# Interleaving the early stages of two halves in smaller pieces, on four engines

**Profile.** How to read it: one execution, slowest core, us unless ns; L and a number is a source line. 1 busy time by engine, 2 the same in 40 slices (tenths; PEclk the granted TensorE clock), 3 DMA queues, 4 the chain that set the end, 5 groups by cost and what they waited for, 6 DMA issues and landing times.

```text
span 238.8 us, 3646 instructions
## 1 busy us (share of the span) xinstructions
PE 225.1 (94%) x1478; PEld 183.2 (77%) x1482; DVE 85.1 (36%) x141; ACT 101.4 (42%) x169; POOL 119.4 (50%) x93
## 2 busy tenths in 40 slices
PE   7699985999969799999999999999999999999995
PEld 2487864978757688888888888888888888888895
DVE  4799675499445622112112200020422222230211
ACT  2476489863683324536525300040545444341000
POOL 1009357803693029999999550044227777444000
PEclk9999997799979999999999999999999999999999
DMA  6962200420002000220601000004011100000021
GB/s 185 421 262 59 78 0 4 125 77 3 0 3 66 0 0 4 66 82 9 194 12 44 34 0 3 0 0 132 0 44 47 45 0 0 3 0 1 34 101 44
DMA packets 5345, 13.02 MB, mean 55 GB/s; under 512 B 720, under 2 KB 1360, under 8 KB 5072
## 3 DMA queue, kind: packets, MB, share of 16 engines
q1 hardware_dynamic: 4896, 11.72, 15.7%
q10 hardware_dynamic: 432, 1.07, 1.3%
HBM read 11.73 MB, written 1.05 MB: 54 GB/s over the span
## 4 chain that ended last, share of the span: by engine, by line
PE 83%; ACT 5%; DVE 5%; DMA 3%; issue 1%; POOL 1%; SPq 1%
PE bank L399 25%; PE bank L401 25%; PE bank L403 25%; DMA raw<-w_stream 3%; PE bank L472 2%; ACT k_x L644 2%; PE bank L498 2%; ACT k_x L667 1%; DVE row_sum L878 1%; PE bank L452 1%; POOL k_x L1070 1%; PE bank L421 1%; PE bank L453 1%; PE bank L454 1%; DVE aux_lo L938 1%
## 5 line engine op out<-in xcount | busy, mean ns | idle before, releaser
L1077 POOL TENSOR_TENSOR h_lo<-tmp_b,h_hi 128x512 fp32r<-128x512 f32 x32 | 40.8, 1292 | 35.2 <-ACT h_hi L692 35.2
L399 PE MATMUL bank<-act_hi,w_hi 128*128 128x512 f32 x152 | 52.9, 397 | 2.2 <-DVE act_lo L915 1.5
L401 PE MATMUL bank<-act_lo,w_hi 128*128 128x512 f32 x152 | 52.5, 394 | 0.0
L403 PE MATMUL bank<-act_hi,w_lo 128*128 128x512 f32 x152 | 52.3, 394 | 0.0
L945 DVE TENSOR_TENSOR tmp_b<-bank,tmp_a 128x512 f32<-128x512 f32 x32 | 21.0, 688 | 82.4 <-PE bank L403 55.5
L1039 POOL TENSOR_TENSOR w_lo<-raw,w_hi 128x512 fp32r<-128x512 f32 (+3 forms) x22 | 35.3, 1616 | 8.8 <-ACT w_hi L626 8.8
L399 PEld LDWEIGHTS bank<-act_hi,w_hi 128*128 128x128 f32 x152 | 28.9, 190 | 10.0 <-issue 3.6
L403 PEld LDWEIGHTS bank<-act_hi,w_lo 128*128 128x128 f32 x152 | 28.9, 190 | 6.2
L401 PEld LDWEIGHTS bank<-act_lo,w_hi 128*128 128x128 f32 x152 | 28.8, 190 | 5.8
L692 ACT ACTIVATE h_hi<-tmp_b 128x512 fp32r<-128x512 f32 x32 | 19.7, 632 | 26.6 <-DVE tmp_b L945 26.5
L703 ACT ACTIVATE tmp_a<-bank 128x512 f32<-128x512 f32 x32 | 17.9, 595 | 25.9 <-PE bank L403 25.8
(11 more groups left out here) (85 smaller groups left out, 254.1 us busy)
## 6 DMA issues: line engine op xcount, KB each, us to landing
raw<-w_stream SPq DMA_DIRECT2D x13, 256.0 KB, 2.9
raw<-w_stream SPq DMA_DIRECT2D x8, 384.0 KB, 3.4
raw<-w_stream SPq DMA_DIRECT2D x3, 512.0 KB, 3.5
k_x<-x_slots ACTq DMA_DIRECT2D x2, 512.0 KB, 6.8
tmp_b<-w_t SPq DMA_DIRECT2D x1, 1024.0 KB, 9.2
resid<-x_feat SPq DMA_DIRECT2D x1, 1024.0 KB, 10.9
out_feat<-tmp_b SPq DMA_DIRECT2D x3, 256.0 KB, 2.1
out_feat<-tmp_b SPq DMA_DIRECT2D x2, 128.0 KB, 1.8
```

The source lines that it names most:

```text
L399: pe.matmul(ps[:, :], w[0], x_hi, start=start, stop=False)
L401: pe.matmul(ps[:, :], w[0], x_lo, start=False, stop=False)
L403: last.append(pe.matmul(ps[:, :], w[1], x_hi, start=False, stop=stop))
L1077: pool.tensor_tensor(lo, tmp_b[:, n % 4, :], f32(hi), ALU.subtract).then_inc(prod_split, 1)
```

**Timings so far.**

| | before |
|---|---|
| time, median of 3 (range) | 240.66 us (240.15 to 241.68) |
| profiled execution, its time / its span | 240.56 us / 238.8 us |
| busy: TensorE, VectorE, ScalarE, GpSimd | 225.1, 85.1, 101.4, 119.4 us |
| chain that ended last, TensorE's share | 83% |
| mean granted TensorE clock (1 is full) | 0.979 |
| TensorE busy and clock, 30 to 40 us | 6.70 us, 0.92 |
| the same, 40 to 50 us | 10.00 us, 0.74 |
| the same, 60 to 70 us | 7.43 us, 0.95 |
| the same, 70 to 80 us | 8.47 us, 0.88 |
| the same, 100 to 140 us | 40.00 us, 1.00 |

**Task.**

```python
def reference(x, itok, fside, cond_w, W_qkv, b_qkv, W_out, b_out,
              Wg, Wu, Wd, Ag, Bg, Au, Bu, Ad, Bd, W1, W2, W3):
    xc = einsum('bct,bcd->bdt', x, cond_w[itok]) + fside[itok][:, :, None]
    q, k, v = split(xc @ W_qkv + b_qkv, 3)               # 16 heads of 16
    att = softmax(where(causal, q @ k.T / 16, -inf))
    x = x + (att @ v) @ W_out + b_out
    lora = lambda x, W, A, B: x @ W + (x @ A[itok]) @ B[itok]
    h = silu(lora(x, Wg, Ag, Bg)) * lora(x, Wu, Au, Bu)
    y = lora(h, Wd, Ad, Bd)
    hidden = fwht(silu(y @ W1.T) * (y @ W3.T))           # length 1024
    return x + hidden @ W2.T
```

**Change tried.** The early stages are cut into single tiles: one conditioned tile, one query or key tile, one value group, one fold piece, and the output projection and adapters by contraction chunk. The gate/up product of a tile is cut in two: the part on the features, and the part on the adapters (`gate_up_adapters`). The four engines' lists are written anew from these pieces, mixing the halves, the PSUM banks are given out by a new explicit plan, and five gate/up tiles of half 0 run alone instead of four. The lists after the paired gate/up tiles are unchanged. In the second half of the extract (ScalarE's list, then VectorE's) only the new lines are shown; the old ones are in the kernel above.

```diff
-ALONE = 4
+ALONE = 5
...
+EARLY_BANKS = [
+    ("xc", 0, 0, 0), ("xc", 0, 1, 1), ("xc", 1, 0, 2), ("xc", 1, 1, 3), ("q", 0, 0, 4),
+    ("k", 0, 0, 5), ("fold", 0, 0, 6), ("k", 0, 1, 7), ("q", 0, 1, 0), ("s", 0, 0, 1),
...
-PRODUCTS = ([("z", 0, a) for a in range(2)] + GATED[:ALONE - 1] + [("z", 1, a) for a in range(2)]
-            + GATED[ALONE - 1:2 * HC] + [("zd", s, 0) for s in range(HALVES)] + GATED[2 * HC:])
+PRODUCTS = ([("z", 0, a) for a in range(2)] + GATED[:ALONE] + [("z", 1, a) for a in range(2)]
+            + GATED[ALONE:2 * HC] + [("zd", s, 0) for s in range(HALVES)] + GATED[2 * HC:])
...
+            def project(s, c, *ms):
+
                 w = weights(W_OUT)
+                pe.wait_ge(y_split, DC * s + c + 1)
+                for m in ms:
+                    ps = claim("o", s, m) if c == 0 else tile("o", s, m)
+                    last = both([ps], unit(w, m * DC + c), rows(aux_hi, aux_lo, c, [s]), c == 0, c == DC - 1)
+                    if c == DC - 1:
...
+            def gate_up(m, *ss):
+
+                w = weights(W_GU + m)
+                for a, name in enumerate(("gate", "up")):
+                    tiles = [claim(name, s, m) for s in ss]
                     for c in range(DC):
+                        pe.wait_ge(x1_split, DC * ss[-1] + c + 1)
+                        both(tiles, unit(w, a * (DC + 1) + c), rows(act_hi, act_lo, c, ss), c == 0, False)
+
+            def gate_up_adapters(m, *ss):
 
                 w = weights(W_GU + m)
                 for a, name in enumerate(("gate", "up")):
                     pe.wait_ge(z_split, 2 * ss[-1] + 2)
+                    last = both([tile(name, s, m) for s in ss], unit(w, a * (DC + 1) + DC),
+                                rows(aux_hi, aux_lo, a, ss), False, True)
                     for s, ins in zip(ss, last):
                         full(ins, name, s, m)
...
-            conditioned(0)
-            qk(0)
-            conditioned(1)
+            conditioned(0, 0)
+            conditioned_bias(0, 0)
+            conditioned(0, 1)
+            conditioned_bias(0, 1)
+            conditioned(1, 0)
+            conditioned(1, 1)
+            conditioned_bias(1, 0)
+            conditioned_bias(1, 1)
+            query(0, 0)
+            key(0, 0)
+            fold(0)
+            key(0, 1)
+            query(0, 1)
             scores(0, 0)
-            v(0)
+            key(1, 0)
             scores(0, 1)
-            qk(1)
+            query(1, 0)
+            key(1, 1)
+            v(0, 0)
             scores(1, 0)
+            fold(1)
+            v(0, 1)
+            query(1, 1)
+            values(0, 0)
+            v(1, 0)
             scores(1, 1)
-            values(0, 0)
             values(0, 1)
-            v(1)
-            project(0)
-            fold()
-            adapters_in(0)
+            fold(2)
+            project(0, 0, 0, 1)
+            v(1, 1)
+            project(0, 1, 0)
+            project(0, 1, 1)
+            fold(3)
+            values(1, 0)
+            adapters_in(0, 0, 0, 1)
+            adapters_in(0, 1, 0)
             gate_up(0, 0)
+            adapters_in(0, 1, 1)
             gate_up(1, 0)
-            values(1, 0)
+            gate_up_adapters(0, 0)
+            gate_up(2, 0)
+            gate_up_adapters(1, 0)
             values(1, 1)
-            gate_up(2, 0)
-            project(1)
-            adapters_in(1)
+            gate_up_adapters(2, 0)
+            project(1, 0, 0, 1)
             gate_up(3, 0)
-            for m in range(ALONE):
+            project(1, 1, 0)
+            gate_up_adapters(3, 0)
+            project(1, 1, 1)
+            gate_up(4, 0)
+            adapters_in(1, 0, 0, 1)
+            gate_up_adapters(4, 0)
+            adapters_in(1, 1, 0)
+            gate_up(0, 1)
+            adapters_in(1, 1, 1)
+            gate_up(1, 1)
+            gate_up_adapters(0, 1)
+            gate_up(2, 1)
+            gate_up_adapters(1, 1)
+            gate_up_adapters(2, 1)
+            for m in range(3, ALONE):
                 gate_up(m, 1)
+                gate_up_adapters(m, 1)
             for m in range(ALONE, HC):
                 gate_up(m, 0, 1)
+                gate_up_adapters(m, 0, 1)
 
...
+            split_weights(W_Q)
+            split_weights(W_K)
+            conditioned_hi(0, 0)
+            fold_raw_hi(0, 1, 2)
+            conditioned_hi(0, 1)
+            fold_raw_hi(3)
+            conditioned_hi(1, 0)
+            split_weights(W_V)
+            conditioned_hi(1, 1)
+            split_weights(W_OUT)
             queries(0, 0)
             keys(0, 0, 0, 1)
+            evacuate_fold(0)
+            keys(0, 1, 0, 1)
+            split_weights(W_A)
             queries(0, 1)
+            split_weights(W_GU)
+            exps(0, 0)
+            keys(1, 0, 0, 1)
+            exps(0, 1)
+            keys(1, 0, 2, 3)
             exps(0, 2)
             queries(1, 0)
+            keys(1, 1, 0, 1)
+            spread_slots(0, 0)
             exps(0, 3)
+            evacuate_v(0, 0)
+            spread_slots(0, 1)
+            keys(1, 1, 2, 3)
+            evacuate_v(0, 1)
+            spread_slots(0, 2)
+            evacuate_fold(1)
+            exps(1, 0)
+            even_heads(0, 0)
             queries(1, 1)
+            even_heads(0, 1)
+            spread_slots(0, 3)
+            exps(1, 1)
+            attention_hi(0, 0)
+            evacuate_v(1, 0)
+            spread_slots(1, 0)
+            even_heads(0, 2, 3)
+            evacuate_fold(2)
+            attention_hi(0, 1)
+            spread_slots(1, 1)
+            evacuate_v(1, 1)
             split_weights(W_GU + 1)
+            residual_hi(0, 0)
+            exps(1, 2)
+            residual_hi(0, 1)
             split_weights(W_GU + 2)
+            even_heads(1, 0)
+            evacuate_fold(3)
+            even_heads(1, 1)
+            split_weights(W_GU + 3)
+            exps(1, 3)
+            adapters_hi(0, 0)
+            adapters_hi(0, 1)
+            attention_hi(1, 0)
+            spread_slots(1, 2)
+            split_weights(W_GU + 4)
             gate(0, 0)
+            spread_slots(1, 3)
+            split_weights(W_GU + 5)
             hidden_hi(0, 0)
             gate(0, 1)
+            even_heads(1, 2)
             hidden_hi(0, 1)
+            even_heads(1, 3)
             gate(0, 2)
...
+            condition_product(0)
+            condition_sum(0)
+            condition_blocks(0)
             condition_bias(0)
+            condition_product(1)
+            condition_sum(1)
+            condition_blocks(1)
+            condition_bias(1)
             weights_lo(W_Q)
+            conditioned_lo(0, 0)
+            conditioned_lo(0, 1)
             weights_lo(W_K)
+            constants()
             weights_lo(W_V)
+            conditioned_lo(1, 0)
+            conditioned_lo(1, 1)
+            keys(0, 0, 2, 3)
+            keys(0, 1, 2, 3)
+            maxima(0, 0)
+            less_maxima(0, 0)
+            maxima(0, 1)
+            sums(0, 0)
+            less_maxima(0, 1)
+            inverses(0, 0)
             maxima(0, 2)
             less_maxima(0, 2)
             maxima(0, 3)
+            sums(0, 1, 2)
             inverses(0, 1)
             turn(0, 0)
             inverses(0, 2)
+            less_maxima(0, 3)
+            turn(0, 1)
             sums(0, 3)
             inverses(0, 3)
+            maxima(1, 0, 1)
             turn(0, 2)
+            less_maxima(1, 0)
             turn(0, 3)
             less_maxima(1, 1)
+            sums(1, 0)
+            inverses(1, 0)
+            odd_heads(0, 0, 1)
+            turn(1, 0)
+            sums(1, 1)
+            attention_lo(0, 0)
+            inverses(1, 1)
+            maxima(1, 2)
+            odd_heads(0, 2, 3)
+            turn(1, 1)
+            attention_lo(0, 1)
+            less_maxima(1, 2)
+            first_residual(0, 0)
+            first_residual(0, 1)
+            residual_lo(0, 0)
+            sums(1, 2)
+            residual_lo(0, 1)
+            inverses(1, 2)
+            maxima(1, 3)
+            less_maxima(1, 3)
+            odd_heads(1, 0)
+            turn(1, 2)
+            sums(1, 3)
+            mask_adapters(0, 0)
+            odd_heads(1, 1)
+            mask_adapters(0, 1)
...
             pool.wait_ge(fbias_made, 4)
             fold_raw_lo(0)
-            fold_raw_lo(1)
             weights_lo(W_OUT)
+            fold_raw_lo(1, 2, 3)
             weights_lo(W_A)
-            fold_raw_lo(2)
-            fold_raw_lo(3)
-            normalised(0, 0, 1)
-            normalised(0, 2)
+            weights_lo(W_GU)
+            normalised(0, 0, 1, 2)
             spread_first(0, 0)
             normalised(0, 3)
-            spread_first(0, 1)
-            spread_first(0, 2, 3)
-            weights_lo(W_GU)
+            spread_first(0, 1, 2)
+            normalised(1, 0)
+            spread_first(0, 3)
+            normalised(1, 1)
+            spread_first(1, 0, 1)
+            normalised(1, 2)
```

(272 more changed lines are left out.)

100 lines of the change are left out of this document (17 added, 83 removed), and 10 rows, old and new, of the table EARLY_BANKS.

**Forecast.** TensorE sets the end; of 12 us of pauses (8) and slow work (4) most should go, less 1 to 2 and 2 us of new waits: net 8.5, so 240.7 - 8.5 = 232 us, range 228.5 to 237.5.

**Outcome.** Faster: a run takes 4.8% less time than it did.

| | before | after |
|---|---|---|
| time, median (range) | 240.56 us (240.15 to 241.68) | 228.77 us (228.69 to 230.36) |
| ratio to before, 95% interval | | 0.952 (0.948 to 0.955) |
| profiled execution, time / span | 240.56 / 238.8 us | 228.75 / 227.0 us |
| TensorE busy, and span less busy | 225.1, 13.7 us | 221.5, 5.5 us |

The kernel became 11.8 us faster. The span shows the same amount: TensorE is idle for 8.2 us less, and its busy time shrank by 3.6 us with the same products. About 0.6 us of this division is no gain: it lies in the first 10 us, where the same 14 warm-up matmuls took 4.67 us before and 5.26 after, and the work behind them started within 0.1 us of the same time. First the page after: busy us by engine, and in 40 slices TensorE's busy tenths and its granted clock.

The account below looks back on a forecast made before the run.

Parts of the forecast that it names:

- The place of the loss: First 85 us of the profile; TensorE runs without a gap from 79 us, so time saved earlier moves the end one for one.
- The idle time, about 8 us: TensorE's pauses before scores, values and adapters of half 1, plus idle time before the first scores: about 8 us.
- The slow work, about 4 us: TensorE work behind each long pause runs slowly, at a granted clock of 0.74 from 40 to 50 us: about 4 us more.
- The allowance for new waits, 3 to 4 us: New waits: 1 to 2 us around the first scores, 2 us around the output projection of half 0, whose filler is thin.
- The way it could have gone slower: Late splits at the start, repeated TensorE pauses, lower clock for some 15 us: near 245 us; slower by over 1% 0.07.
- the first query projection: At the start, ends near 16 us instead of 14, but the second half's conditioning, 3.4 us, already lies behind it.

**Why the prediction was right, and which terms were off.**

The main cause of the 11.8 us is that TensorE no longer waits for softmax, splits and copies between 20 and 80 us, and no longer works slowly behind those waits. From 20 us to the same point of the work (80 us before, 68.2 us after) its idle time fell from 7.6 to 0.1 us and its busy time from 52.4 to 48.1 us. No wait of TensorE's is listed in the trace after 11.6 us.

**The place of the loss.** The prediction held that time saved in the first 80 us moves the end one for one. That was right: behind that point both kernels take the same 130 us for the same 575 matmuls. The place was also confirmed by runs. Two whole gate/up tiles moved into the late pauses of the kernel before, on TensorE's list alone, gave 3.3 us (240.48 to 237.19), and a fifth tile of half 0 that runs alone gave 1.7 us more (235.45). From the other side, the kernel after with its late part put back into whole pieces took 234.96 us, so that the new early lists, with the new bank plan, gave 5.5 us. The two parts make 10.5 of the 11.8 us; the other 1.3 us are not assigned.

**The idle time, about 8 us.** It was sized about right: the trace of before has 7.6 us of it between 20 and 80 us, and all but 0.1 us went.

**The slow work, about 4 us.** As a term of the sum it was right: 4.3 us of busy time went between 20 us and that point. But only part of it could be won by itself. With matmuls of zeros in the four pauses of the kernel before, the granted clock was 1.00 in the two stretches where it had been 0.51 and 0.57, and the time fell by only 1.4 us (239.10). Behind the first pause, ahead of the last scores of half 1, the faster work met the next waits: the projection of half 0 started only 0.46 us sooner, behind two new waits of 0.96 and 0.79 us, and the adapters of half 0 started at 52.91 us with and without the zeros. Behind the second pause, ahead of the last values of half 1, the faster pace counted in full: the adapters of half 1 started at 77.54 instead of 79.07 us. So in the first stretch the slow pace hid behind the chain through ScalarE, VectorE and GpSimd, and in the second it was a cost of its own. That the clock follows from the pauses is borne out by the timed executions: over the whole span it was 1.00 in 9 of 10 with the zeros and 0.979 to 0.993 in all 13 of the kernel before. The Trainium skill says (TensorE: Matmul & The Clock Gate, Part 1) that the throttled clock is the default and that activity releases it; these clocks agree.

**The allowance for new waits, 3 to 4 us.** This is the term that failed: none of it came, and that is why the likeliest time, 232 us, was 3.2 us too high: 240.7 less the full 12 us is 228.7, and 228.77 was measured. The prediction feared new waits at the first scores and a thin filler around the output projection of half 0. The first scores started at 21.3 us in both kernels, with the conditioning of the second half done ahead of them in both, and the projection showed no wait. Such waits are real where the other lists nearly stay: with one early piece moved in the kernel before, 1.2 us came up at the values of half 0 and 1.5 us at the projection. The change rewrote the other lists too, and results were ready sooner: GpSimd ended the last spread of half 0 at 40.41 instead of 41.75 us and the last spread of half 1 at 61.1 instead of 67.6 us. That this is what kept the feared waits away is likely, but no run shows it by itself.

**The way it could have gone slower.** The prediction's rival was that late splits at the start bring repeated pauses and a low clock. They did not come: the first query projection ended near 16 us as forecast, and in the trace after the granted clock is 1.00 in every stretch. A low clock was not quite gone: one of the four executions after took 230.36 us, at a mean clock of 0.993. The fear was not idle, though. With the zeros kept and three weight splits merely moved behind the attention output on ScalarE, the kernel took 241.41 us, 2.3 us more than with the zeros alone, because the residual and GpSimd's spread then came later.

**What stays open.** The early part was not split by engine, and the new lists were not run without the new bank plan. With one early move, the value projection of half 0 behind the queries and keys of half 1, the kernel before took 239.38 us. In its profiled execution 1.8 us of waits left the scores, and 2.7 us came up at the values and the projection behind them; the clock from 39 to 45.3 us was 1.00. That shows that this move is not enough, but not which of the lists is.

**What to carry to other kernels.**

When the engine that sets the end is idle, list for each pause which work is ready then, and cut pieces until every pause has its own. Where the data are ready early, reordering that engine alone can do (here 3.3 us for two late tiles moved). Where they are not, one piece moved mostly moves the wait (here 1.1 us for one early move), and the lists of the engines that make the data were rewritten with it (5.5 us). Price slow work behind a pause by the next wait after it: here one slow stretch cost 1.5 us, and the other nothing until the waits around it went as well.

**What the runs showed of the hardware.**

The clock behind the same pause differs from one profiled execution to another. In three kernels with the same lists up to there and the same 2.37 us of waiting ahead of the last scores, the granted clock from 39 to 45.3 us was 0.51, 0.73 and 1.00 in the profiled executions. In 13 timed executions the kernel before took 239.1 to 239.2 us (3 times), 240.4 to 240.5 us (7) or 241.7 to 241.8 us (3); with zeros in the pauses 9 of 10 took 239.0 to 239.2 us. What makes the three levels was not traced, and the mean granted clock does not sort them: 0.993 stands beside 239.1 us and beside 240.5 us.
